# Float16 parts in the first token stage, token loops written out, the division moved behind the offset

**Trace summary.** How to read it: one execution, slowest core, us unless ns; L and a number is a source line. 1 busy time by engine, 2 the same in 40 slices (tenths; PEclk the granted TensorE clock), 3 DMA queues, 4 the chain that set the end, 5 groups by cost and what they waited for, 6 DMA issues and landing times. The chain is left out here.

```text
span 5484.0 us, 127257 instructions
## 1 busy us (share of the span) xinstructions
PE 4936.2 (90%) x45644; PEld 1816.2 (33%) x45644; DVE 4764.2 (87%) x9029; ACT 4196.8 (77%) x8039; POOL 1234.6 (23%) x2879
## 2 busy tenths in 40 slices
PE   7997998989888877889699999999999999999677
PEld 4652222222222225666222222222222222222466
DVE  5548999999999957999899999999999999997355
ACT  3445888888888874555399999999999999999332
POOL 0002434344444434666200000000000000000243
PEclk9997999999999998999699999999999999999899
DMA  4552222222222216565111111111011011010565
GB/s 151 188 174 64 67 64 71 60 72 60 71 62 69 64 50 180 171 167 147 51 37 31 34 36 33 32 36 36 28 36 37 28 36 36 30 34 22 145 195 169
DMA packets 376614, 421.82 MB, mean 77 GB/s; under 512 B 113456, under 2 KB 274768, under 8 KB 376048
## 3 DMA queue, kind: packets, MB, share of 16 engines
q1 hardware_dynamic: 376048, 414.38, 25.6%
HBM read 233.73 MB, written 178.26 MB: 75 GB/s over the span
## 5 line engine op out<-in xcount | busy, mean ns | idle before, releaser
L1360 DVE TENSOR_REDUCE b_bank_max<-b_scores 128x2 f32<-128x1024 f32 x2048 | 2338.0, 1215 | 38.0 <-PE b_scores L1202 37.8
L1308 ACT ACTIVATE b_probs<-b_scores_t 128x512 f32<-128x512 f32 x4096 | 2226.7, 597 | 162.7 <-PE b_scores_t L1215 77.9
L1308 ACT ACTIVATE a_probs<-a_scores_t 128x512 f32<-128x512 f32 (+1 forms) x2560 | 1284.0, 555 | 293.6 <-PE a_scores_t L1215 267.3
L1233 PE MATMUL b_out_acc<-b_probs,b_v_ones 128*32 128x256 f32 x16384 | 1308.6, 391 | 45.8 <-issue 24.1
L1354 DVE CUSTOM_DVE_ANT_0 a_added<-a_scores,hide 128x128 bf16<-128x128 f32 (+3 forms) x2048 | 910.1, 486 | 94.9 <-PE a_scores L1202 76.1
L1202 PE MATMUL b_scores<-b_k_ops,b_q_ops 48*128 48x512 f16 x4096 | 792.8, 383 | 43.9 <-DVE b_bank_max L1360 26.1
L1215 PE MATMUL b_scores_t<-b_q_ops,b_k_ops 50*128 50x512 f16 x4096 | 800.8, 387 | 16.7 <-ACT b_probs L1308 13.9
L1233 PE MATMUL a_out_acc<-a_probs,a_v_ones 128*32 128x256 f32 (+1 forms) x10240 | 765.3, 371 | 2.1 <-ACT a_out_tile L1291 2.1
L1151 POOL TENSOR_SCALAR_AFFINE_SELECT a_probs<-a_probs 128x128 f32<-128x128 f32 x2048 | 556.7, 292 | 607.0 <-ACT a_probs L1308 597.4
L1202 PE MATMUL a_scores<-a_k_ops,a_q_ops 48*128 48x512 f16 (+3 forms) x3072 | 521.8, 336 | 127.7 <-DVE a_bank_max L1360 54.9
L1360 DVE TENSOR_REDUCE a_bank_max<-a_scores 128x2 f32<-128x1024 f32 x512 | 624.3, 1219 | 11.2 <-PE a_scores L1202 2.2
(11 more groups left out here) (141 smaller groups left out, 4310.1 us busy)
## 6 DMA issues: line engine op xcount, KB each, us to landing
t_x_tile<-in_x SPq DMA_DIRECT2D x64, 512.0 KB, 4.4
attended_a<-a_out_tile SPq DMA_DIRECT2D x64, 512.0 KB, 3.8
attended_b<-b_out_tile SPq DMA_DIRECT2D x64, 512.0 KB, 2.7
a_q_ops<-q_parts_a SPq DMA_DIRECT2D x384, 64.0 KB, 2.7
a_k_ops<-k_parts_a SPq DMA_DIRECT2D x384, 64.0 KB, 2.8
b_q_ops<-q_parts_b SPq DMA_DIRECT2D x384, 64.0 KB, 2.2
q_parts_a<-t_part SPq DMA_DIRECT2D x128, 128.0 KB, 3.2
k_parts_a<-t_part SPq DMA_DIRECT2D x128, 128.0 KB, 2.2
```

The source lines that it names most:

```text
L1233: mm = nc.tensor.matmul(out_acc[32 * j:32 * j + 32, to:to + queries], v_ones[g][:, i, j % KH, :], probs[(g * NB + n) % NB_BUF][:, j, at:at ...
L1308: nc.scalar.activation(probs[(g * NB + n) % NB_BUF][:, j, 0:WIDTH[n]], scores_t[(G * NB * g + x) % ST][:, 0:WIDTH[n]], ACT.Exp, scale=unsc ...
L1360: ins = nc.vector.tensor_reduce(dst, bank[:, :, 0:hi - lo], AX.X, ALU.max)
```

**Starting point.**

| what | value |
| --- | --- |
| median of 3 runs | 5477.28 us (5476.46 to 5479.85) |
| the profiled execution's own time | 5485.73 us |
| span of the profile | 5484.0 us |
| PE busy | 4936.2 us (90%) |
| DVE busy | 4764.2 us (87%) |
| ACT busy | 4196.8 us (77%) |
| POOL busy | 1234.6 us (23%) |
| t1's tiles (ScalarE's copies of the transposed tile, first to last start) | 41.3 to 388.4 us |
| the same of t2's second transposes | 2097.2 to 2630.8 us |

**Reference program.**

```
x = x + attn_a(layernorm(x))        # 16 heads of 16, causal; W_qkv (768x256), W_out
x = x + ffn(layernorm(x))           # int4-rounded kernel 256x256, + bias + lora
x = x + attn_b(layernorm(x))        # rotary, 4 shared kv heads, all positions
x = x + ffn(layernorm(x))
# x is (16, 1024, 256) float32, so 32 tiles of 512 tokens
# attn_a: qkv = x @ W_qkv.T; softmax(q k^T * 16**-0.5, causal) v; @ W_out.T
```

**Change tried.** Three things are changed. All token stages are written out, without a hardware loop. GpSimd's division waits until VectorE has formed the offset of the tile before. In t1 the normed, transposed tile and the weights are held as two float16 parts each, and a product is the sum of high x high, low weight x high and high weight x low; for that the columns of the values' weights are divided by their norms times a constant, and the rows of W_out are multiplied by the same.

```diff
-def rounds(eng, body, stages):
-    first, last = 8, TILES - 4
-    for i in range(first):
-        body(i, i // 4, i % 4)
-    with eng.Fori(first // 4, last // 4) as n:
-        for u in range(4):
-            body(4 * n + u, n, u)
-    for i in range(last, TILES + stages - 1):
+def rounds(body, stages):
+    for i in range(TILES + stages - 1):
         body(i, i // 4, i % 4)
...
# t2 and t3, GpSimd
                 def divide(t, r, k):
+                    wait(pool, offset_ready["a"], t)
                     pool.wait_ge(wide_loaded[k % 2], 16 * EC * (2 * r + k // 2 + 1))
                     nc.gpsimd.tensor_tensor(att[k][:, :, :], att[k][:, :, :], recip_wide[k][:, :, :], ALU.mult)\
                         .then_inc(att_ready, 1)
...
# t1, TensorE
+    TERMS = [(0, 0), (1, 0), (0, 1)]
...
                 def projections(t, r, k):
-                    pe.wait_ge(flip_copied, t + 1)
+                    pe.wait_ge(flip_high, t + 1)
                     for c, (kind, at_c) in enumerate(chunks):
                         wait(pe, low_ready, NC * (t - 1) + c + 1)
-                        for e in range(EC):
-                            mm = nc.tensor.matmul(proj[c][:, :], W_OF[kind][:, e, at_c * P:(at_c + 1) * P],
-                                                  flip_q[k % 2][:, e, :], start=(e == 0), stop=(e == EC - 1))
+                        first = AT[kind] + at_c * P
+                        for wp, xp in TERMS:
+                            if c == 0 and xp == 1:
+                                pe.wait_ge(flip_low, t + 1)
+                            for e in range(EC):
+                                mm = nc.tensor.matmul(proj[c][:, :], w["qkv"][wp][:, e, first:first + P],
+                                                      flip_q[k % 2][xp][:, e, :], start=((wp, xp, e) == (0, 0, 0)),
+                                                      stop=((wp, xp) == TERMS[-1] and e == EC - 1))
                         mm.then_inc(proj_ready, 1)
...
# the same three terms in values(); the transposes wait for flip_low of the tile before
...
# t1, ScalarE and VectorE
-                    nc.scalar.copy(flip_q[k % 2][:, :, :], flipped[:, :, :]).then_inc(flip_copied, 1)
+                    nc.scalar.copy(flip_q[k % 2][0][:, :, :], flipped[:, :, :]).then_inc(flip_high, 1)
...
+                def low_flipped(t, r, k):
+                    dve.wait_ge(flip_high, t + 1)
+                    nc.vector.tensor_tensor(flip_q[k % 2][1][:, :, :], flipped[:, :, :], flip_q[k % 2][0][:, :, :],
+                                            ALU.subtract).then_inc(flip_low, 1)
...
                     if norm:
                         norm_of(*norm)
                     if project:
                         low(*project)
+                    if turn:
+                        low_flipped(*turn)
...
# weights' phase: TensorE sums the squares of the values' weights by column and by row
+                for c in range(EC):
+                    nc.tensor.matmul(sums_v[:, :], ones[:, :], square_v[:, c, :], start=(c == 0), stop=(c == EC - 1))
+                for f in range(EC):
+                    for c in range(EC):
+                        mm = nc.tensor.matmul(turned_v[:, f:f + 1], square_v[:, c, f * P:(f + 1) * P], ones[:, 0:1],
+                                              start=(c == 0), stop=(c == EC - 1))
...
# ScalarE: roots, and the high parts of the weights
+                nc.scalar.activation(norm_v[:, :], sums_v[:, :], ACT.Sqrt)
+                nc.scalar.activation(rows_v[:, :], turned_v[:, :], ACT.Sqrt).then_inc(rooted, 1)
+                for c in range(EC):
+                    act.wait_ge(scaled, c + 1)
+                    nc.scalar.copy(w["qkv"][0][:, c, 0:2 * E], qkv[:, c, 0:2 * E]).then_inc(high, 1)
+                act.wait_ge(scaled, EC + 1)
+                nc.scalar.copy(w["qkv"][0][:, :, 2 * E:], qkv[:, :, 2 * E:]).then_inc(high, 1)
...
# VectorE: squares, scaling, the rows of W_out, the low parts
+                then(nc.vector.reciprocal(by_v[:, :], norm_v[:, :]))
+                then(nc.vector.tensor_scalar(by_v[:, :], by_v[:, :], UNIT, None, ALU.mult))
+                for c in range(EC):
+                    ins = nc.vector.tensor_tensor(qkv[:, c, 2 * E:], qkv[:, c, 2 * E:], by_v[:, :], ALU.mult)
+                ins.then_inc(scaled, 1)
+                then(nc.vector.tensor_scalar(rows_v[:, :], rows_v[:, :], TINY, 1.0 / UNIT, ALU.max, ALU.mult))
+                for c in range(EC):
+                    nc.vector.tensor_scalar(w["outT"][:, c, :], w["outT"][:, c, :], rows_v[:, c:c + 1], None, ALU.mult)
+                nc.vector.tensor_tensor(w["qkv"][1][:, :, 0:2 * E], qkv[:, :, 0:2 * E], w["qkv"][0][:, :, 0:2 * E],
+                                        ALU.subtract)
+                nc.vector.tensor_tensor(w["qkv"][1][:, :, 2 * E:], qkv[:, :, 2 * E:], w["qkv"][0][:, :, 2 * E:],
+                                        ALU.subtract)
```

More of the change, by code:

```diff
@@ L101, in weights_phase @@
         by_q_b, by_k_b = sb("by_q_b", [P, NG, G, D // 2]), sb("by_k_b", [P, KB // 2])
+        qkv = sb("qkv", [P, EC, 3 * E])
+        square_v, norm_v, by_v = sb("square_v", [P, EC, E]), sb("norm_v", [P, E]), sb("by_v", [P, E])
+        rows_v = sb("rows_v", [P, EC])
         lora = ctx.enter_context(nc.psum_tensor("lora", [P, EC, E], F32))
+        sums_v = ctx.enter_context(nc.psum_tensor("sums_v", [P, E], F32))
+        turned_v = ctx.enter_context(nc.psum_tensor("turned_v", [P, EC], F32))
         sums_a = ctx.enter_context(nc.psum_tensor("sums_a", [P, 2 * E], F32))
@@ L106, in weights_phase @@
         qk_a_loaded, qk_b_loaded = sem("qk_a_loaded"), sem("qk_b_loaded")
-        zeroed, built, rowmax, allmax = sem("zeroed"), sem("masks_built"), sem("row_max"), sem("core_max")
+        built, rowmax, allmax = sem("masks_built"), sem("row_max"), sem("core_max")
         step, lora_done = sem("quant_step"), sem("lora_done")
-        ones_ready, squared, summed = sem("ones_ready"), sem("squared"), sem("summed")
-        paired, rooted, bias_step = sem("paired"), sem("rooted"), sem("bias_step")
+        squared, summed = sem("squared"), sem("summed")
+        paired, rooted, bias_step, scaled, high = sem("paired"), sem("rooted"), sem("bias_step"), sem("scaled"), sem("qkv_high")
         with nc.Block() as block:
@@ L115, in _ @@
                 sp.dma_start(ffn_raw[:, :, :], src["ffn"].rearrange("(c p) n -> p c n", p=P)).then_inc(ffn_loaded, 16)
-                sp.dma_start(w["qkvT"][:, :, :], src["qkvT"].rearrange("(c p) n -> p c n", p=P)).then_inc(qk_a_loaded, 16)
+                sp.dma_start(qkv[:, :, :], src["qkvT"].rearrange("(c p) n -> p c n", p=P)).then_inc(qk_a_loaded, 16)
                 for dst, name in ((w["q_b"][:, :, :], "q_b"), (w["kv_b"][:, :, 0:KB], "k_b")):
@@ L134, in _ @@
             def _(pool):
+                nc.gpsimd.memset(ones[:, :], 1.0).then_inc(built, 1)
                 nc.gpsimd.memset(const["eps"][:, :], EPS).then_inc(built, 1)
-                nc.gpsimd.memset(ones[:, :], 1.0).then_inc(ones_ready, 1)
                 nc.gpsimd.memset(const["shift"][:, :], -SHIFT).then_inc(built, 1)
                 for m in ("ident", "hide"):
-                    nc.gpsimd.memset(const[m][:, :], 0.0).then_inc(zeroed, 1)
-                pool.wait_ge(zeroed, 2)
+                    nc.gpsimd.memset(const[m][:, :], 0.0).then_inc(built, 1)
+                pool.wait_ge(built, 5)
                 nc.gpsimd.affine_select(out=const["ident"][:, :], in_=const["ident"][:, :], compare_op=ALU.not_equal,
@@ L148, in _ @@
                 nc.gpsimd.memset(w["bias_parts"][:, :], 0.0).then_inc(built, 1)
-                pool.wait_ge(built, 6)
+                pool.wait_ge(built, 9)
                 pool.wait_ge(rowmax, 1)
@@ L171, in _ @@
                 mm.then_inc(lora_done, 1)
-                pe.wait_ge(ones_ready, 1)
+                pe.wait_ge(built, 1)
                 pe.wait_ge(squared, 1)
@@ L182, in _ @@
                 mm.then_inc(summed, 1)
+                pe.wait_ge(squared, 4)
+                for c in range(EC):
[4 more added lines that the diff above has]
+                                              start=(c == 0), stop=(c == EC - 1))
+                mm.then_inc(summed, 1)
             @block.scalar
@@ L189, in _ @@
                 nc.scalar.activation(norm_b[:, :], pairs_b[:, :], ACT.Sqrt).then_inc(rooted, 1)
+                act.wait_ge(summed, 3)
+                nc.scalar.activation(norm_v[:, :], sums_v[:, :], ACT.Sqrt)
[5 more added lines that the diff above has]
+                nc.scalar.copy(w["qkv"][0][:, :, 2 * E:], qkv[:, :, 2 * E:]).then_inc(high, 1)
             @block.vector
@@ L204, in _ @@
                 dve.wait_ge(qk_a_loaded, 16)
-                nc.vector.tensor_tensor(square_a[:, :, :], w["qkvT"][:, :, 0:2 * E], w["qkvT"][:, :, 0:2 * E],
+                nc.vector.tensor_tensor(square_a[:, :, :], qkv[:, :, 0:2 * E], qkv[:, :, 0:2 * E],
```

(72 more changed lines are left out.)

**Predicted.** TensorE was taken to set the first stage's pace, VectorE to be nearly full in the second, and x's transfer to hold up the third. Sum: 5477 - 80 + 7 - 25 - 8 = 5371 us, range 5325 to 5402.

**After the run.** Change in run time: -2.8%.

The changed kernel takes 5324.13 us (median of 4 runs, 5322.59 to 5327.32) against 5476.87 us for the kernel before, a ratio of 0.9721 with a 95% interval of 0.9704 to 0.9738. That is 152.7 us less, where 106 had been predicted.

What follows compares the result with a forecast made beforehand.

Steps and rivals of the forecast that it cites:

- The float16 products: First token stage, TensorE: three float16 products replace each float32 one; a tile falls from 11.2 to 8.7 us, 80 us saved.
- The new subtraction: First token stage, VectorE: one more pass of about 1.2 us for the low half, some 7.5 us a tile, under TensorE.
- The weights' phase: Weights' phase: values' norms, scaling and splitting add about 7 us of VectorE in series.
- The strongest way to slower: First stage: TensorE granted half its clock, 17.4 us a tile, adds 198 us, end about 5650 us; slower given 0.03.
- The division in t2: Second token stage: division behind the offset mostly holds up the following subtraction instead; gain 0.8 us a tile, 25 us.
- The third stage: Third token stage: VectorE waits 5.00 us a round for x; shorter offset and written-out loops together save 8 us.
- Loops written out may issue transfers a little sooner: Third token stage: written-out loops may issue transfers a little sooner; part of the 8 us, not sized alone.
- There a shorter offset gains little: Third token stage: VectorE waits for the transfer of x, so a shorter offset gains little; not sized alone.

**Why the prediction was wrong in size, and where it was right.**

The time came out at 5324.1 us, 152.7 us below the 5476.9 of before; predicted were 5371 us and a range of 5325 to 5402, which misses it by 0.9 us. The main cause of the gain is two changes of similar weight: the float16 products in t1 (with them put back to float32 alone the kernel took 5401.9 us, so 77.8 us) and the wait before GpSimd's division (as the only change it took 5420.2 us where the kernel before took 5480.1, and shortened t2 from 702.3 to 635.1 us). The error lies almost wholly in the second: t2 got 73.4 us shorter in the traces where 25 had been forecast.

**The float16 products, forecast at 2.5 us a tile and 80 in all: right.** The prediction took 0.21 us for a 512-column float16 product, half for 256 columns and about 1 us of transposes, hence 8.7 us a tile. Measured were 8.72 us ((318.7 - 48.3) / 31), and TensorE was busy for 269.9 of 271 us. That the hundredths agree is luck: the terms as written add up to 8.6, the products measured 8.2 us a tile and not 7.6, and all else that TensorE does fits into the other 0.5. A 512-column float32 product cost 227.2 / 256 = 0.89 us and a float16 one 0.226, a quarter of it, so three in its place save a quarter. The new subtraction cost VectorE 1224 ns a tile and stayed under TensorE, as forecast (VectorE was busy for 215.5 of the 271 us). The Trainium skill, page "FP8 and Floating Point Precision", section "TensorE Precision Notes", lists four passes for true float32, the last being low by low; the trace agrees, with 0.89 us against 0.226.

**The weights' phase, forecast at 7 us longer: right.** t1's first copy came 7.0 us later.

**The strongest way to slower, half the clock under denser float16 products: did not happen.** The granted clock of t1 was 0.99 of the upper level before and after.

**The division in t2, forecast at 25 us: this step failed; it was 67 to 73 us.** The prediction said that behind the offset the division "will mostly hold up the following subtraction instead, so most of the loss moves", and gave 0.8 us a tile. It saw that the tiny offset lasted 3.32 us beside a division of 2.34, but took for granted that the division goes on holding whatever VectorE does next, and priced the new place by the next instruction in program order, the subtraction that forms a float16 rest. The runs showed two things in its place.

First, the subtraction was already under way when the offset's signal reached GpSimd, so the division waited for it: 0.68 us for the subtraction, 2.75 in place of 2.34 for the division. VectorE's instructions had lost so much before because GpSimd went from its last addition into the division without a gap, and an instruction issued during the addition waited for both (the offset was issued at 2347.13 and ended at 2350.45, the division at 2350.43). Behind the wait the offset still sits out the addition, but no more than that (0.99 us on average).

Second, the instructions that came next are not held at all. The residual's addition reads one input from PSUM and one from SBUF and took 1212 ns both with and without the division beside it, and the statistics took 414 ns both times. The trace of the kernel before has this beside GpSimd's other work: in t2 the statistics of the first layernorm (`t_stats_a`) ran beside it and those of the second (`t_stats_f`) did not, at 414 ns each. Moving the division behind the second offset, beside a reciprocal, a shuffle and a product of two SBUF tensors, gave 0.55, 0.74 and 1.96 us where they take 0.55, 0.74 and 0.68: only the last was held, and t2 grew by 38.6 us to 667.5. The Trainium skill, page "SBUF — State Buffer", section "Who interferes with whom", states that a VectorE instruction with two SBUF inputs contends with a GpSimd instruction that reads SBUF, that one with at most one SBUF input outside the two-port modes does not, and that whoever comes first has the shared ports for its whole instruction. The trace agrees on all three: 1.96, 1212 ns and 2.75 us.

That it is the division's length and place and not the loops was shown by two more runs. With only 8 of 1024 columns divided and all else as before, t2 took 633.5 us. With the loops written out and nothing else, it took 698.5 us and the offset still lasted 2838 ns. So the loss did not move, it vanished: 2.15 us of VectorE's time a tile (1.52 on the offset, 0.63 on the subtractions), until TensorE, busy for 451 of 458 us, set t2's pace at 14.88 us.

**The third stage, forecast at 8 us: the sum of two mis-sized terms, 15.5 us.** "Loops written out may issue transfers a little sooner" was right in kind and too small: alone it shortened t3 from 391.0 to 357.9 us. In the looped rounds SyncE now reaches the transfer of x 0.90 us earlier (2.69 us after the first issue, not 3.59) and each round hangs on that transfer; this is some 0.9 of the 1.41 us that such a round lost, and the rest was not taken apart. "There a shorter offset gains little" left out the other side: the wait ties the division to the previous tile's residual and statistics. With it taken away in t3 alone, the kernel took 5308.4 us and t3 365.1 instead of 375.5 us. The wait made a chain of out projection, residual, statistics, offset, division and out projection again, 10.05 us long. It costs most where no transfer limits the round any more: behind the last reciprocal, as the pipeline drains, t3 took 44.0 us with it and 37.4 without, 6.6 of the 10.4 us.

**What stays open.** With written-out loops alone t3 took 357.9 us, yet 365.1 us in the kernel after without t3's wait. The drain is the same in both, 37.4 us; the 31 rounds take 308.2 and 314.9 us, and nothing run here tells why. t2 took 635.1 and 636.3 us in the two kernels with the wait and float32 products in t1, 628.9 and 626.2 us in the two with float16 ones. That is not a gain of the float16 products: away from the ends of the stage a tile mostly takes 14.8 to 14.9 us in all four. The kernel that kept the loop took 15.4 us for about one tile in four, and the one that had it written out took 21.76 us for its first interval, with 8.5 us of waiting for x, against 17.86 and 16.61 us in the float16 kernels, with 4.8 and 3.5 us of it. Why that transfer comes later was not found.

**What to carry to other kernels.**

Before pricing an overlap of GpSimd and VectorE, list which of VectorE's instructions read two tensors from SBUF; only those were held by GpSimd's work here, and a reordering that puts it beside a PSUM-reading addition or statistics can make it free (67 us of t2 for one wait). Look also for GpSimd instructions back to back: a short VectorE instruction issued during the first waits out both. And put such a wait only in the stage that needs it: in t3, where VectorE has slack, the same line cost 10 us. Look at a stage's drain as well as at its rounds: 6.6 of these 10 us were there, where an average over the rounds does not show them.

**What the runs showed of the hardware that was not expected.**

- A 128x4 instruction on VectorE that takes 0.16 us alone took 3.32 us, as it did not get in between two consecutive GpSimd instructions (1.59 and 2.34 us, the second starting as the first ended). With a wait between the two it took 1.02 us.
- SyncE issues the same four groups of transfers faster in written-out code than in the hardware loop: 0.58 against 0.67 us for the reciprocals' store, 1.23 against 1.48 for the pair of loads, and 2.69 against 3.59 us from the first issue to that of x. The written-out rounds of the kernel with the loop have 2.78 us.
- In t1, with float32 products, a tile took 11.22 us written out and 11.20 looped: the loop cost nothing there. In t2, where TensorE was the limit too once the division waited, about one tile in four took 15.4 us in the loop instead of 14.85, and none of the steady ones did so written out. So TensorE being the limit does not by itself make a loop free.
